# Two-layer graph attention on one core: the first adjacency loaded by column blocks, one for each slot of the first unit

**Trace summary.** One profiled execution on the slowest core, in us unless ns is written; L12 is line 12 of the kernel. 1 busy time (PEld: TensorE's weight loads), 2 busy tenths in 40 slices (PEclk: granted clock), 3 DMA queues, 4 the chain that ended last, 5 costly groups with the idle time before them and its releaser, 6 DMA issues.

```text
span 3044.6 us, 143649 instructions
## 1 busy us (share of the span) xinstructions
PE 2552.2 (84%) x68140; PEld 2462.6 (81%) x68140; DVE 2329.4 (77%) x3350; ACT 2194.4 (72%) x1411; POOL 61.4 (2%) x92
## 2 busy tenths in 40 slices
PE   4698899887897879988799787897878988998985
PEld 3698788787897879977789787897778977897875
DVE  2577877777887788877787777887778778888875
ACT  1577678658786587866788657886678766997885
POOL 0000000000000000000000000000000000000000
PEclk9799999998999999999899898999989989999998
DMA  5732231004510044101440014400242000100110
GB/s 123 95 44 47 36 58 39 17 17 74 105 38 17 9 94 82 35 17 35 95 59 31 17 38 92 59 31 17 43 91 41 31 17 31 59 32 17 45 44 30
DMA packets 47420, 144.61 MB, mean 47 GB/s; under 512 B 4208, under 2 KB 5872, under 8 KB 38640
## 3 DMA queue, kind: packets, MB, share of 16 engines
q0 software_dynamic: 17408, 33.56, 12.4%
q1 hardware_dynamic: 29424, 101.86, 9.5%
HBM read 218.76 MB, written 17.30 MB: 78 GB/s over the span
## 4 chain that ended last, share of the span: by engine, by line
PE 42%; DVE 32%; ACT 12%; issue 12%; DMA 1%; SPq 0%; DVEq 0%; POOL 0%; ACTq 0%; POOLq 0%
PE bank L361 32%; DVE G L722 9%; ACT L L468 8%; PE bank L334 7%; DVE L L714 6%; DVE st L678 3%; ACT X L437 2%; DVE tt L640 2%; DVE V L613 2%; PE bank L347 1%; DVE M L557 1%; DVE X L705 1%; PE bank L326 1%; DVE X L673 1%; DVE tt L644 1%
## 5 line engine op out<-in xcount | busy, mean ns | idle before, releaser
L468 ACT ACTIVATE L<-sB,sd 128x2048 int8<-128x2048 f32 x1024 | 1981.9, 1995 | 288.0 <-PE bank L361 270.8
L361 PE MATMUL bank<-V,G 128*128 128x65 f16 x32768 | 1162.2, 197 | 277.6 <-DVE tt L644 128.8
L361 PEld LDWEIGHTS bank<-V,G 128*128 128x128 fp8e4 x32768 | 1108.0, 99 | 295.7 <-issue 169.1
L361 PE MATMUL bank<-V,L 128*128 128x65 f16 x32768 | 1142.1, 195 | 67.2 <-DVE tt L640 47.0
L361 PEld LDWEIGHTS bank<-V,L 128*128 128x128 fp8e4 x32768 | 1102.6, 99 | 89.8 <-issue 74.1
L714 DVE SCALAR_TENSOR_TENSOR L<-L,M 128x1024 int32<-128x1024 int32 x512 | 624.4, 1220 | 234.4 <-ACT L L468 229.5
L722 DVE SCALAR_TENSOR_TENSOR G<-M,L 128x1024 int32<-128x1024 int32 x512 | 623.7, 1218 | 0.0
L573 DVE TENSOR_TENSOR F<-bank,bx 128x256 f32<-128x256 f32 x256 | 108.1, 423 | 241.2 <-PE bank L334 241.0
L334 PE MATMUL bank<-Wx,XT 128*128 128x264 f32 x1024 | 270.5, 403 | 21.7 <-ACT XT L404 19.5
L404 ACT ACTIVATE XT<-bank 128x512 f32<-128x512 f32 x128 | 74.6, 595 | 255.8 <-PE bank L326 255.8
L334 PEld LDWEIGHTS bank<-Wx,XT 128*128 128x128 f32 x1024 | 182.9, 193 | 54.5 <-ACT XT L404 24.8
(11 more groups left out here) (65 smaller groups left out, 701.8 us busy)
## 6 DMA issues: line engine op xcount, KB each, us to landing
sB<-s_rows SPq DMA_DIRECT2D x64, 1024.0 KB, 4.9
stage<-in_adj_dram POOLq DMA_DIRECT2D x64, 512.0 KB, 8.7
X<-in_x_dram SPq DMA_DIRECT2D x8, 2048.0 KB, 11.3
out_dram<-X SPq DMA_DIRECT2D x8, 2048.0 KB, 11.8
s_rows<-sT SPq DMA_DIRECT2D x16, 32.0 KB, 1.8
X<-in_L_gnn_W_dram SPq DMA_DIRECT2D x2, 128.0 KB, 2.3
Wx<-in_L_gnn_W_dram SPq DMA_DIRECT2D x2, 128.0 KB, 2.2
bx<-in_L_gnn_b_dram SPq DMA_DIRECT2D x1, 128.0 KB, 3.2
```

The lines of the kernel that those rows point to most:

```text
L361: last = pe.matmul(o, weights(buf, slot, i, r), V[:, n % 2, t, 2 * q + part, :], start=t == 0 and i % PER_BANK == 0 and part == 0, stop=t ...
L468: last = act.activation(L8[:, slot % RING, :].bitcast(I8).rearrange("p (i r) -> p i r", r=2)[:, :, r], sB[:, n % 2, :], ACT.Sign, bias=sd[ ...
```

**Starting point.**

| what | before |
|---|---|
| time, median of 3 runs | 3047.29 us (3034.59 to 3050.12) |
| profiled execution | 3046.39 us, span 3044.6 us, mean granted clock 0.944 |
| TensorE busy | 2552.2 us (84%) |
| VectorE busy | 2329.4 us (77%) |
| ScalarE busy | 2194.4 us (72%) |
| chain that ended last | PE 42%, DVE 32%, ACT 12%, issue 12%, DMA 1% |
| TensorE busy / clock, 60 to 80 us | 3.75 of 20 us / 0.60 |
| TensorE busy / clock, 80 to 100 us | 5.59 of 20 us / 0.50 |
| TensorE busy / clock, 120 to 140 us | 19.71 of 20 us / 1.00 |

**Computes.**

```python
def gat(X, A, W, b, a_src, a_dst):             # b only in layer 0
    Wh = (X @ W + b).reshape(B, N, H, F)
    e = leaky_relu(src[:, :, None, :] + dst[:, None, :, :], 0.2)   # src, dst: Wh . a_src, Wh . a_dst
    e = where(A[..., None] > 0, e, -big)
    alpha = softmax(e, axis=2)                 # over the neighbours j
    return einsum('bijh,bjhf->bihf', alpha, Wh)
x = layernorm(x + gat(x, adj, W0, b0, a0))
x = layernorm(x + elu(gat(x, adj, W1, a1_src, a1_dst)))
```

**Change tried.** For batch 0 a load now takes 256 neighbours j (columns) of all 2048 nodes i, as two transfers (r = 0 and 1), so that one load and its two transposes give all that one slot needs. Only the first load's two jobs stay ahead of slot 0; the next two follow the matmuls of slot 0, and so on up to slot 6. VectorE inserts two jobs and then does the lower and the upper mask of that slot. The jobs of batch 1 start at slot 8 (16 jobs over 20 slots). The load of batch 1's features x is issued behind the first two spreads of s.

```diff
--- before.py
+++ after.py
@@ -98,7 +98,7 @@
 
     for b in range(1, B):
         n0 = AT[b, 0, 0]
-        start = J * max(n0 - 8, 0)
+        start = J * max(n0 - 8, 1)
         if b >= 3:
             put(DVE_JOBS, start, "clear", b)
         span([("M", b, t) for t in range(T)], start, min(4 * J, J * n0 - 4 - start), PE_JOBS)
@@ -137,8 +137,10 @@
         jobs.sort(key=lambda job: 0 if job[0] in ("lower", "upper") else 1 if job[0] in "MP" else 2)
 
 
-    ORDER = stream_jobs(0) + [("S", 0)] + [("M", 0, t) for t in range(T)]
+    ORDER = stream_jobs(0) + [("S", 0), ("M", 0, 0), ("M", 0, 1)]
     FIRST_JOBS = len(ORDER)
+    for p in range(J - 1):
+        PE_JOBS[p] = [("M", 0, 2 * p + 2), ("M", 0, 2 * p + 3)]
     for slot in range(SLOTS):
         ORDER += PE_JOBS.get(slot, [])
     assert len(ORDER) == len(set(ORDER)) == len(STREAM) * (GROUPS + T + 1) + B * T
@@ -209,6 +211,7 @@
         x_v = x.rearrange("b (j p r) c -> b p j (r c)", p=P, r=2)
         out_v = out.rearrange("b (j p r) c -> b p j (r c)", p=P, r=2)
         adj_v = adj.rearrange("b (i p r) j -> b i p r j", p=P, r=2)
+        adj_cols = adj[0].rearrange("(i p r) (c j) -> c p i r j", p=P, r=2, j=2 * P)
 
         def xbuf(b):
             return X[:, b % 3, :, :].rearrange("p (j r) c -> p j (r c)", r=2)
@@ -268,9 +271,9 @@
                     sp.dma_start(out_v[b], xbuf(b)).then_inc(out_dma[b % 2], 16)
 
                 load_x(0)
-                load_x(1)
                 spread_s(0)
                 spread_s(1)
+                load_x(1)
                 sp.wait_ge(s["const_ready"], 1)
                 load_x(2)
                 for n in range(UNITS):
@@ -342,7 +345,7 @@
                     else:
                         _, b, t = job
                         c = b * GROUPS + t // 2
-                        pe.wait_ge(stage_dma[c % 2], 16 * (c // 2 + 1))
+                        pe.wait_ge(stage_dma[c % 2], 16 * (c // 2 + 1 + min(c // 2 + 1, GROUPS // 2)))
                         for j in range(J):
                             last = pe.transpose(bk[:, j * P // 2:(j + 1) * P // 2].bitcast(F16),
                                                 stage[:, c % 2, t % 2, j * 2 * P:(j + 1) * 2 * P].bitcast(F16),
@@ -488,6 +491,11 @@
                     k = b * GROUPS + c
                     if k >= 2:
                         pool.wait_ge(s["mask_transposed"], 2 * (k - 1))
+                    if b == 0:
+                        to = stage[:, k % 2, :, :].rearrange("p h (i r j) -> p (h i) r j", r=2, j=2 * P)
+                        for r in range(2):
+                            pool.dma_start(to[:, :, r, :], adj_cols[c, :, :, r, :]).then_inc(stage_dma[k % 2], 16)
+                        return
                     pool.dma_start(stage[:, k % 2, :, :], adj_v[b, c], max_dma_last_dim=4 * N)\
                         .then_inc(stage_dma[k % 2], 16)
 
@@ -505,7 +513,7 @@
                 for slot in range(SLOTS):
                     for job in POOL_JOBS.get(slot, []):
                         maximum(job[1])
-                    for kind, b, t in [j for j in PE_JOBS.get(slot, []) if j[0] == "M"]:
+                    for kind, b, t in [j for j in PE_JOBS.get(slot, []) if j[0] == "M" and j[1] > 0]:
                         k = b * GROUPS + t // 2 + 2
                         if t % 2 == 1 and k < B * GROUPS:
                             load_mask(k // GROUPS, k % GROUPS)
@@ -549,11 +557,13 @@
                 def insert(b, t):
                     dve.wait_ge(s["mask_transposed"], b * T + t + 1)
                     masks_read()
-                    m = M[:, :, t * P // 2:(t + 1) * P // 2]
-                    new = bank[BANK_OF["M", b, t]][:, :].bitcast(I32).rearrange("p (j w) -> p j w", j=J)
+                    new = bank[BANK_OF["M", b, t]][:, :].bitcast(I32)
                     if b == 0:
-                        dve.tensor_scalar(m, new, bit_word(b), None, ALU.bitwise_and).then_inc(s["mask_ready"], 1)
+                        dve.tensor_scalar(M[:, t // 2, t % 2 * 512:(t % 2 + 1) * 512], new, bit_word(b), None,
+                                          ALU.bitwise_and).then_inc(s["mask_ready"], 1)
                     else:
+                        m = M[:, :, t * P // 2:(t + 1) * P // 2]
+                        new = new.rearrange("p (j w) -> p j w", j=J)
                         dve.scalar_tensor_tensor(m, new, bit_word(b), m, ALU.bitwise_and, ALU.bitwise_or)\
                             .then_inc(s["mask_ready"], 1)
                     inserted[0] += 1
@@ -760,12 +770,17 @@
                 exponents(0)
                 for i in range(6):
                     split(0, i)
-                for t in range(T):
-                    insert(0, t)
                 for slot in range(SLOTS + 3 * J):
+                    if slot < J:
+                        insert(0, 2 * slot)
+                        insert(0, 2 * slot + 1)
+                        lower_mask(slot)
+                        upper_mask(slot)
+                        side_jobs(slot)
+                        continue
                     if slot < SLOTS:
                         lower_mask(slot)
-                    if 0 < slot <= SLOTS:
+                    if J < slot <= SLOTS:
                         upper_mask(slot - 1)
                     side_jobs(slot)
```

**After the run.** About level: a run takes 0.32% less time than it did.

The changed kernel takes 3033.8 us (median of 20 runs, 3026.52 to 3042.05) against 3045.01 us (3034.59 to 3050.12) for the kernel before on the same chips: ratio 0.9968, 95% interval 0.9958 to 0.9977, so 11.2 us faster by the medians and 9.7 us (0.3%) by the ratio. Single executions of one kernel spread over some 15 us, so the spans of two profiled executions (3044.6 and 3034.2 us) say less than the ratio; what a trace is good for here is the first 150 us, whose steps moved by up to 40 us.

The account below looks back on a forecast made before the run. Where the change acts, loads of the first adjacency were taken to bound the kernel. Unit 0 ending 12 us earlier, less about 3 us for batch 1's moved jobs, gave about 9 us gain: 3038 us, range 3018 to 3064 us.

Parts of the forecast that it names:

- within 0.5%: Whole kernel: the class in which its time changes by no more than 0.5% either way, given chance 0.45.
- Slot 0 at about 76 us: Start of unit 0: signs from 70.86 us, two activations 3.9 us, lower mask 1.2 us; some 34 us earlier.
- A slot of about 7 us, the first ones slower, unit 0 in 61 us: Unit 0: matmuls, transposes, second insert and lower mask run serially in each slot, about 7 us; the unit takes 61 us.
- End of unit 0 12 us earlier: End of the first unit: at about 137 us, 12 us earlier than the 148.8 us before.
- About 3 us for the jobs of batch 1 moved out of unit 0: Behind unit 0: some five jobs of batch 1 come back later at 0.45 to 0.7 us each, about 3 us.
- A column block takes 8 to 10 us at 60 to 80 ns for a packet of 1 KB: Batch 0's adjacency loads: 128 packets of 1 KB on each engine, estimated 60 to 80 ns each, 8 to 10 us a block.
- near to two slots' allowance: Batch 0's adjacency loads: a block's 8 to 10 us set against the time two slots allow with two buffers.
- The way to the other side, blocks of 15 us or more and 3065 us: Adjacency loads: small packets or GpSimd descriptors make blocks 15 us or more, TensorE idles, about 3065 us; slower class 0.24.

**Why the prediction was right, and where its terms missed.**

The forecast was 3038 us, some 9 us of gain, with 3018 to 3064 us as range and "within 0.5%" as the likeliest class. Measured were 3033.8 us and 11.2 us. **The main cause is the one named: slot 0 starts behind one load of adjacency instead of eight, at 70.34 us instead of 110.46 us, and most of these 40.1 us is given back inside the first unit, which now runs as a serial chain of 7.3 to 9.0 us for each slot.** With only that undone (column loads kept, all 16 transposes and inserts again ahead of slot 0), slot 0 began at 120.71 us and the kernel took 3057.38 us, 10.6 us more than the kernel before. With the slot-by-slot order kept and only the loads put back to row blocks in 8 KB packets, the kernel kept its gain at 3035.64 us (its masks of batch 0 then hold other neighbours' bits, with the same work on the engines).

- *Slot 0 at about 76 us.* It came at 70.34 us. The term that failed is the arrival of s, the node scores that ScalarE turns into signs: the forecast took the signs to begin at 70.86 us as before, and they began at 65.04 us. Some 2.5 us of that is an earlier start-up (the maximum over the batch, which comes just before s is sent, at 55.92 us instead of 58.41 us). The other 3.3 us is a shorter landing of s (6.6 us from issue instead of 9.9 us). With the load of batch 1's x back ahead of it the signs still began at 65.74 us; with the adjacency in 8 KB packets at 69.79 us. So the form of the adjacency load beside it made the difference, not the order of x. The earlier start-up goes with it too: the first work of VectorE, which waits for the small attention vectors, began at 22.5 to 22.7 us in all four kernels with column loads and at 25.5 to 26.4 us in all four with row loads, and the maximum followed at 55.8 to 56.6 us and 57.6 to 58.4 us. The queues show where the transfers beside the load gain. The lines below cover the landing of s (packets, MB, share of 16 engines' time; q0 is the adjacency, q1 what SyncE issues). In the changed kernel, from 58.5 to 65 us:

```profile
q1 hardware_dynamic: 187, 1.40, 53.7%
q0 software_dynamic: 326, 0.08, 31.9%
```

  In the kernel before, from 61 to 71 us:

```profile
q0 software_dynamic: 267, 0.52, 60.2%
q1 hardware_dynamic: 191, 1.43, 35.4%
```

  The same 1.4 MB of the other queue took 6.5 us in the one and 10 us in the other. Beside it went 326 and 267 packets of adjacency, but these wrote 0.08 MB in the changed kernel and 0.52 MB in the kernel before. From 67 to 77 us, with both queues of the changed kernel still busy, the engines took 1215 packets of the adjacency and 1210 others.
- *A slot of about 7 us, the first ones slower, unit 0 in 61 us.* Measured 7.34 us: matmuls and the transposes behind them 5.1 us, then 2.27 us until insert and lower mask are through. The unit took 60.2 us to the end of its last matmul (before 38.3 us). This term held, though the slow patches fell elsewhere: besides slot 0 with 9.04 us, slots 2 and 6 took 8.8 us, with the same 2.27 us wait and slower matmuls. The granted clock of the changed kernel shows it (length, busy time of TensorE, of its loads, VectorE, ScalarE and GpSimd, clock, DMA share, GB/s, by stretch):

```profile
79.00:87.00 8.00, 5.35 (x153) 5.18 (x154) 4.37 (x6) 8.00 (x5) 1.75 (x2) 1.00 1.25 213
87.00:95.00 8.00, 6.26 (x141) 6.08 (x137) 2.97 (x4) 3.46 (x3) 1.75 (x2) 0.79 1.25 83
95.00:103.00 8.00, 5.21 (x148) 5.04 (x149) 4.37 (x6) 4.56 (x3) 1.75 (x2) 1.00 1.19 77
```

  A mean of 0.79 is a stretch partly at 1.2 and partly at 2.4 GHz. The first 64 matmuls after 13 us of idling took 3.68 us, later ones 2.16 us. The Trainium skill, "TensorE: Matmul & The Clock Gate", Part 1, says that the throttled state is the default and that activity releases it; by that rule, the trace agrees for the first slot, where the forecast had it. These rows add that the clock also fell in a stretch behind one in which TensorE had been busy for 5.35 of 8 us.
- *End of unit 0 12 us earlier.* It was 18 us earlier (130.5 against 148.8 us), 6 us of it from the earlier signs. Unit 1's first matmul then waited 2.99 us for VectorE, so 15.6 us were left at its start. The sum had no term for that.
- *About 3 us for the jobs of batch 1 moved out of unit 0.* The term can't be read apart from what else moves in these units. In the changed kernel the lead fell by 6.6 us between slots 12 and 28, and came back by 1.6 us up to slot 48. All seven traces of kernels with this shift have that dip: 4.0 to 7.5 us lost against the kernel before between slots 12 and 28, 1.6 to 6.8 us regained by slot 48. With that shift alone the old kernel gained 4.4 us by slot 8, lost 5.75 us by slot 28 and took 3042.59 us against 3045.75 us, ratio 0.9998: as a change by itself it costs nothing measurable at the end. The whole sum came near partly by luck: it had 6 us too little of lead at the end of unit 0 (12 instead of 18), and gave back 4 us too little behind it (3 instead of some 7, from 18.3 us to the 11.2 us of the medians).
- *A column block takes 8 to 10 us at 60 to 80 ns for a packet of 1 KB.* Somewhat too dear, and the 60 to 80 ns were an assumption that no row of the kernel before shows. In the changed kernel's DMA view of 88 to 92 us, when little else ran, the queue moved this:

```profile
q0 software_dynamic: 1317, 0.33, 122.1%
```

  1317 packets in 4 us over 16 engines is one every 49 ns on each, so a block of 2048 needs 6.2 us. By the share of 122.1%, which is how the forecast measured its 0.35 us for a packet of 8 KB, a packet took 59 ns, near what was assumed; what the forecast left out is that they overlap. Where the loads alone set the pace, with all transposes ahead of slot 0, the queue moved this from 90 to 112 us:

```profile
q0 software_dynamic: 6489, 1.63, 120.4%
```

  That is one packet every 54 ns and 6.9 us for a block, against 5.8 to 6.4 us (6.1 us on average) between the transposes of row blocks in the kernel before, from 82 us on. The Trainium skill, "DMA: Bandwidth & Descriptors", Specifications, puts the least transfer for full rate at 512 B; here packets that write 256 B (and read 1 KB) needed some 14% more time for a block than those that write 2 KB (6.9 against 6.1 us), which agrees with it in direction.

  The forecast called this price "near to two slots' allowance". That holds for one block from issue to transpose, since there are two buffers, but the blocks follow each other one for each slot of 7.34 us. At 8 to 10 us a block each would have lost 1 to 3 us of the head start that the first ones have (an estimate from these numbers); at 6.2 to 6.9 us none was lost, by a margin of 0.4 to 1.1 us a block that the forecast didn't see.
- *The way to the other side, blocks of 15 us or more and 3065 us.* It didn't happen: no transpose of the changed kernel waited for its load, and with 8 KB packets instead the slots were as long (7.34 us) and the kernel took 3035.64 us. But the margin was small. The third block, beside s and two loads of x, did take longer than 15 us: its two transfers landed 19.6 us after their issue by the median. They were issued from 57.63 us on, and the transposes that need them stand at 83.4 us. With the transposes moved between the two halves of the matmuls, the 2.27 us wait for VectorE became waits of 1.4 to 2.9 us for the load.

Not settled: how the lead of 8.0 us at slot 28 becomes 11.2 us in the medians. The traces show leads of 6 to 12 us along the way, and single executions differ by as much.

**What to carry to other kernels.**

A start that waits for a whole tensor can be cut up so that it waits for an eighth, but what the cut gives is the earlier start less what the pieces add between themselves: here 40.1 us less 24.5 us by the start of the second unit. Before pricing small packets, look whether the load would be on the chain at all, and hold the price against the time of a step that needs one load. Then look at what it does to the transfers beside it: here they landed earlier. When a wait for one engine is taken out of such a chain, look for what stands just behind it.

**What was not expected of the hardware.**

- Packets that read 1 KB and write 256 B came every 49 ns on each of 16 engines (0.33 MB in 4 us, 84 GB/s written) in the best stretch, and every 54 ns (74 GB/s) where they set the pace; those that read 8 KB and write 2 KB moved 78 to 88 GB/s in the kernel before (97 to 101 us, 86 to 106 us).
- With both queues busy from 67 to 77 us, the engines took adjacency packets and others nearly one for one (1215 and 1210), so the queue with small packets got few of the bytes (0.31 of 2.75 MB).
- Beside such a load two spreads of s landed in 6.6 us, and beside those of 2 KB in about 10 us (58.46 to 65.04 us against 60.95 to 70.86 us). Loads of 0.2 KB at the start landed in 5.4 us (median of eight) instead of 8.6 us.
- The second transfer of each column block was issued 2 to 6 us behind the first in five of the eight blocks, with GpSimd idle for "issue", as these lines of its timeline in the changed kernel show; before, one transfer for a block had no such gap. With all transposes first, one such gap was 13.67 us.

```profile
84.76 0.87 POOL L497 DMA_DIRECT2D stage<-in_adj_dram  x1 [1.17 <-PE bank L350]
90.30 0.87 POOL L497 DMA_DIRECT2D stage<-in_adj_dram  x1 [4.66 <-issue]
```
